# A graph network on one core: VectorE's tables for later layers moved behind the first diagonals, the first power cut to one column, the last tiles taken one at a time

**Profile.** The page is one execution under the profiler, slowest core; times in us unless marked ns, Lnnn a source line. Parts: engine busy times, 40 slices in busy tenths (PEclk is TensorE's granted clock), DMA queues, the critical chain, the costliest instruction groups (busy, mean ns, idle before and its releaser), DMA issues.

```text
span 857.7 us, 15728 instructions
## 1 busy us (share of the span) xinstructions
PE 802.1 (94%) x5203; PEld 559.7 (65%) x5203; DVE 456.1 (53%) x1450; ACT 217.6 (25%) x321; POOL 76.3 (9%) x134
## 2 busy tenths in 40 slices
PE   8877778888999999999999999999999999989996
PEld 4433344444554555546555446998989998989996
DVE  7999999999732112123121222267676876343222
ACT  2799999852300101010000000011111111000000
POOL 2000000002000000000000000123233222011000
PEclk6899999999999999999999999999999999999999
DMA  8000000001000000240100024103112252122110
GB/s 203 21 2 1 1 1 2 1 4 20 26 25 7 25 25 10 68 96 1 31 5 20 25 56 117 31 21 89 31 50 72 62 130 68 37 78 74 49 47 24
DMA packets 37693, 35.48 MB, mean 41 GB/s; under 512 B 3591, under 2 KB 37560, under 8 KB 37635
## 3 DMA queue, kind: packets, MB, share of 16 engines
q1 hardware_dynamic: 37221, 34.51, 15.6%
q10 hardware_dynamic: 414, 0.20, 0.1%
HBM read 19.77 MB, written 14.46 MB: 40 GB/s over the span
## 4 chain that ended last, share of the span: by engine, by line
PE 69%; DVE 25%; issue 3%; ACT 2%; POOL 1%; DVEq 0%; ACTq 0%; SPq 0%; POOLq 0%
PE P L1256 29%; PE P L1266 26%; DVE SX L852 14%; DVE lohot L849 4%; PE P L1322 4%; PE P L1377 3%; PE P L1305 2%; PE P L1230 1%; ACT AT L667 1%; DVE SX L1106 1%; DVE B L1100 1%; PE P L1193 1%; DVE SX L1035 1%; PE P L1365 1%; DVE stats L1042 1%
## 5 line engine op out<-in xcount | busy, mean ns | idle before, releaser
L1266 PE MATMUL P<-SX,AT 125*125 125x256 f16 x2500 | 278.4, 274 | 2.2 <-DVE SX L1035 2.2
L1266 PEld LDWEIGHTS P<-SX,AT 125*125 (+1 forms) x2500 | 275.3, 137 | 3.8 <-issue 2.4
L1256 PE MATMUL P<-AT,SX 125*128 (+2 forms) x1400 | 269.8, 352 | 0.3 <-DVE SX L902 0.3
L1256 PEld LDWEIGHTS P<-AT,SX 125*128 125x128 f16 x1400 | 127.6, 97 | 135.1 <-DVE SX L902 0.4
L1230 PE MATMUL P<-SX,lohot 128*128 128x500 f16 x548 | 148.8, 401 | 36.9 <-DVE SX L852 19.3
L852 DVE TENSOR_SCALAR SX<-SX 128x500 f16<-128x500 f16 x548 | 149.3, 349 | 1.3 <-PE P L1230 0.9
L1230 PEld LDWEIGHTS P<-SX,lohot 128*128 128x128 f16 x548 | 76.5, 145 | 108.5 <-issue 89.6
L967 DVE SCALAR_TENSOR_TENSOR SX<-P,tabs,SX 125x256 f16<-125x256 f32 (+1 forms) x50 | 20.9, 478 | 129.7 <-ACT SX L699 129.7
L667 ACT ACTIVATE AT<-P 128x1000 f16<-128x1000 f32 x79 | 78.2, 990 | 31.5 <-PE P L1230 31.5
L699 ACT ACTIVATE SX<-P,tabs 125x256 f16<-125x256 f32 (+1 forms) x50 | 19.8, 475 | 243.5 <-PE P L1322 243.5
L672 ACT ACTIVATE P<-zero 128x1000 f32<-128x1000 f32 x75 | 75.5, 1007 | 7.1 <-ACT AT L667 0.4
(11 more groups left out here) (158 smaller groups left out, 386.6 us busy)
## 6 DMA issues: line engine op xcount, KB each, us to landing
SX<-xparts SPq DMA_DIRECT2D x15, 448.0 KB
SX<-in_x SPq DMA_DIRECT2D x12, 448.0 KB
xparts<-SX SPq DMA_DIRECT2D x10, 448.0 KB
base<-SX SPq DMA_DIRECT2D x25, 112.0 KB
SX<-base SPq DMA_DIRECT2D x6, 448.0 KB
out<-SX SPq DMA_DIRECT2D x12, 224.0 KB
xparts<-SX SPq DMA_DIRECT2D x23, 112.0 KB
SX<-xparts SPq DMA_DIRECT2D x15, 52.0 KB
```

What stands on the lines that cost most here:

```text
L1256: last = pe.matmul(P[:, 2 * (k % 2) + h, 0:nt * TR], lhs, rhs, start=first and u == 0 and a == 0, stop=final and u == n - 1 and a == 1)
L1266: last = pe.matmul(P[0:TR, bank + j // 2, (j % 2) * D:(j % 2 + 1) * D], lhs, rhs, start=first and u == 0 and a == 0 and j % 2 == 0, stop=f ...
```

**Starting point.**

- time, median of 3 runs (lowest to highest): 857.68 us (857.44 to 859.85)
- the profiled execution's own time: 859.56 us
- its span in the trace: 857.7 us
- PE busy: 802.1 us (94%)
- DVE / ACT / POOL busy: 456.1 / 217.6 / 76.3 us
- granted PE clock, 205 to 250 us and 825 to 851 us: 1.00
- a tile's evacuation in layers 3 and 4 (L1035), mean: 474 ns
- a tile's normalisation (L1029), mean: 419 ns
- rstd power on two columns / one column (L591), mean: 723 / 572 ns
- L579 on 4 / 5 / 14 columns: 1132 / 1207 / 2744 ns
- last stores, DMA queues busy: about 855.6 to 857.2 us

**Reference program.**

```python
def gcn(h, W, b):                       # three of these, the first two with relu
    xw   = h @ W
    dinv = rsqrt(deg + 1)
    agg  = segment_sum(xw[src] * (dinv[src] * dinv[dst])[:, None], dst)
    return agg + (dinv * dinv)[:, None] * xw + b

x = layernorm(x + gcn(relu(gcn(relu(gcn(x, W1, b1)), W2, b2)), W3, b3))
sparse = top32_of_each_row(x @ W_neigh)            # the rest of a row is zero
neigh  = segment_sum(sparse[src], dst) / maximum(deg, 1)[:, None]
out    = layernorm(x + x @ W_self + neigh)
```

**Change tried.** POWERS gets a first piece of one column, so that L579 runs on 1, 3, 5 and 14 columns; the copy of the later degree columns stands one tile further back in VectorE's order. The split of W2 and W3 and the degree tables stand in a function that VectorE calls after the diagonals of chunk 0. In chunks 4 and 6 of layer 4 the third and the fourth tile are units of their own, the fourth in PSUM bank 6; evacuation, statistics, rstd, normalisation and store go by these units, and VectorE's and GpSimd's layer 4 is written out instead of looped.

```diff
 SUMS = (((4, 21),), ((1, 4), (21, 24)), ((0, 1), (24, 25)))
-POWERS = ((1, 5), (5, 10), (10, 24))
+POWERS = ((1, 2), (2, 5), (5, 10), (10, 24))
+
+EARLY = 5
...
+def units(i):
+
+
+    nt = chunk(i)[1]
+    return [*pairs(nt)[:-1], (2, 3), (3, 4)] if i >= 4 and i % 2 == 0 else pairs(nt)
+
+
+def units_before(i):
+
+    return sum(len(units(c)) for c in range(i))
...
+    APART = 6
...
             for n, (a, b) in enumerate(POWERS):
-                pool.wait_ge(s_degc, min(n + 1, 2))
+                pool.wait_ge(s_degc, 1 if b <= EARLY else 2)
                 pool.tensor_tensor(dinv[:, a:b], deg[:, a:b], mhalf[:, a:b], ALU.pow).then_inc(s_pow, 1)
...
-            def layer4(i, k):
-                finish_rstd(chunk(i)[1], PAIRS + pairs_before(i))
-
-            chunks(pool, layer4)
+            for i in range(NC):
+                finish_rstd(units(i), PAIRS + units_before(i))
...
-                for a, b in pairs(nt):
+                for a, b in units(i):
                     sp.wait_ge(s_ln, NT + first_of(i) + b)
...
             dve.wait_ge(s_dcol, 1)
-            c = POWERS[0][1]
+            c = EARLY
             dve.tensor_scalar(deg[:, 1:c], P[0:TR, DB, 1:c], 1.0, None, ALU.add).then_inc(s_degc, 1)
             dve.wait_ge(s_diag, 1)
...
             for n, t in enumerate(ORDER):
                 if n == 1:
+                    dve.wait_ge(s_pow, 2)
+                if n == FIRST - 1:
                     dve.wait_ge(s_dcol, 2)
                     dve.tensor_scalar(deg[:, c:NT - 1], P[0:TR, DB + 1, c:NT - 1], 1.0, None,
                                       ALU.add).then_inc(s_degc, 1)
...
-            link(dve.tensor_scalar(W2p[:, :, 0, :], W[:, :, D:2 * D], WS, None, ALU.mult))
-            link(dve.scalar_tensor_tensor(W2p[:, :, 1, :], W[:, :, D:2 * D], WS, W2p[:, :, 0, :],
-                                          ALU.mult, ALU.subtract))
-
-            for k in range(HB):
-                last = dve.tensor_scalar(W3p[k][:, 0, :], W3[:, k, :], WS, None, ALU.mult)
-            link(last)
-            for k in range(HB):
-                last = dve.scalar_tensor_tensor(W3p[k][:, 1, :], W3[:, k, :], WS, W3p[k][:, 0, :],
-                                                ALU.mult, ALU.subtract)
-            link(last)
-
             dve.tensor_reduce(blocksel[:, :], ident.rearrange("p (q t) -> p t q", q=4)[:, 0:NT, :],
                               axis=mybir.AxisListType.X, op=ALU.add)
 
-            link(dve.tensor_scalar(rdeg, deg, WS, None, ALU.mult))
-            link(dve.reciprocal(rdeg, rdeg))
-            link(dve.tensor_scalar(rneigh, deg, -1.0, 1.0, ALU.add, ALU.max))
-            link(dve.reciprocal(rneigh, rneigh))
-            link(dve.tensor_scalar(rdeg1, rdeg, 1.0 / WS1, None, ALU.mult))
-            dve.sem_inc(s_rd, 1)
             dve.wait_ge(s_sdt, 1)
...
+            def later_tables():
+
+                link(dve.tensor_scalar(W2p[:, :, 0, :], W[:, :, D:2 * D], WS, None, ALU.mult))
+                link(dve.scalar_tensor_tensor(W2p[:, :, 1, :], W[:, :, D:2 * D], WS, W2p[:, :, 0, :],
+                                              ALU.mult, ALU.subtract))
+
+                for k in range(HB):
+                    last = dve.tensor_scalar(W3p[k][:, 0, :], W3[:, k, :], WS, None, ALU.mult)
+                link(last)
+                for k in range(HB):
+                    last = dve.scalar_tensor_tensor(W3p[k][:, 1, :], W3[:, k, :], WS, W3p[k][:, 0, :],
+                                                    ALU.mult, ALU.subtract)
+                link(last)
+
+                link(dve.tensor_scalar(rdeg, deg, WS, None, ALU.mult))
+                link(dve.reciprocal(rdeg, rdeg))
+                link(dve.tensor_scalar(rneigh, deg, -1.0, 1.0, ALU.add, ALU.max))
+                link(dve.reciprocal(rneigh, rneigh))
+                link(dve.tensor_scalar(rdeg1, rdeg, 1.0 / WS1, None, ALU.mult))
+                dve.sem_inc(s_rd, 1)
+
             def layer1(i, k):
                 n = chunk(i)[1] * TR
                 b = 2 * (k % 2)
@@ -986,6 +1005,9 @@
                 dve.tensor_tensor(hT[:, 1, :, 0:n], P[:, b:b + 2, 0:n], hT[:, 0, :, 0:n],
                                   ALU.subtract).then_inc(s_z, 1)
                 diagonals(i)
+                if k == 0:
+
+                    later_tables()
                 dve.wait_ge(s_w1x, i + 1)
                 rectify(i, 4, 0)
...
-            def normalise(i, k, before, bank, scale, ready, apart=False):
+            def normalise(i, k, before, bank, scale, ready, parts, apart=False):
...
-                for h, (a, b) in enumerate(pairs(nt)):
+                for h, (a, b) in enumerate(parts):
                     ready(h)
                     for j in range(a, b):
-                        last = dve.scalar_tensor_tensor(ring_tile(k, j),
-                                                        P[0:TR, bank + j // 2, (j % 2) * D:(j % 2 + 1) * D],
+                        p, side = (APART, 0) if (a, b) == (3, 4) else (bank + j // 2, j % 2)
+                        last = dve.scalar_tensor_tensor(ring_tile(k, j), P[0:TR, p, side * D:(side + 1) * D],
                                                         scale[:, bass.ds(t0 + j, 1)], ring_tile(k, j),
                                                         ALU.mult, ALU.add)
...
                     else:
-                        dve.wait_ge(s_used, 3 * NC * NC + 2 * NC * (i - 1) + NC * (h + 1))
+                        dve.wait_ge(s_used, 3 * NC * NC + 4 * NC + NC * (units_before(i) - units_before(3) + h + 1))
 
                 dve.wait_ge(s_xr[k % 2], len(ROWS) * (16 * (4 - k % 2) + 8 * (i + 2 - k % 2)))
-                normalise(i, k, PAIRS + pairs_before(i), 4 if k == 2 else 2 * ((3 * NC + k) % 2), rneigh, ready, k >= 2)
-
-            chunks(dve, layer4)
+                normalise(i, k, PAIRS + units_before(i), 4 if k == 2 else 2 * ((3 * NC + k) % 2), rneigh, ready,
+                          units(i), k >= 2)
+
+            for i in range(NC):
+                layer4(i, i if i < 3 else 3 + (i - 3) % 2)
...
                             lhs = AT[0:TR, bass.ds(t * AC + (t0 + j) * TR, TR)]
+                            b, side = (APART, 0) if l == 3 and tiles == (3, 4) else (bank + j // 2, j % 2)
                             for a in range(2):
                                 rhs = X[0:TR, bass.ds(t * 2 * D + a * D, D)]
 
 
-                                last = pe.matmul(P[0:TR, bank + j // 2, (j % 2) * D:(j % 2 + 1) * D],
-                                                 lhs, rhs, start=first and u == 0 and a == 0 and j % 2 == 0,
+                                last = pe.matmul(P[0:TR, b, side * D:(side + 1) * D],
+                                                 lhs, rhs, start=first and u == 0 and a == 0 and side == 0,
...
-                    for tiles in pairs(CT):
-                        pe.wait_ge(s_aev, PAIRS + pairs_before(i - 1))
+
+                    for tiles in units(k):
+                        pe.wait_ge(s_aev, PAIRS + (units_before(2) + 2 * (i - 3) if k == 3
+                                                   else units_before(3) + 3 * (i - 4)))
                         aggregate(i, k, 3, lambda q: None, tiles=tiles)
```

More of the change, by code:

```diff
@@ L530, in _ @@
                 if i + 2 < NC:
-                    sp.wait_ge(s_out[i % 2], PER * sum(len(pairs(chunk(c)[1])) for c in range(i % 2, i + 1, 2)))
+                    sp.wait_ge(s_out[i % 2], PER * sum(len(units(c)) for c in range(i % 2, i + 1, 2)))
                     load_ring(i + 2, base_dram)
             for r in range(2):
-                sp.wait_ge(s_out[r], PER * sum(len(pairs(chunk(c)[1])) for c in range(r, NC, 2)))
+                sp.wait_ge(s_out[r], PER * sum(len(units(c)) for c in range(r, NC, 2)))
         @block.gpsimd
@@ L582, in _, with finish_rstd @@
                                ALU.pow).then_inc(s_pow, 1)
-            def finish_rstd(nt, before):
-                for h, (a, b) in enumerate(pairs(nt)):
+            def finish_rstd(parts, before):
+                for h, (a, b) in enumerate(parts):
                     pool.wait_ge(s_mv, before + h + 1)
@@ L613, in _ @@
                 if i != 1:
-                    finish_rstd(chunk(i)[1], pairs_before(i))
+                    finish_rstd(pairs(chunk(i)[1]), pairs_before(i))
                 if i + 1 < NC:
@@ L617, in _ @@
                 if i == 0:
-                    finish_rstd(chunk(1)[1], pairs_before(1))
+                    finish_rstd(pairs(chunk(1)[1]), pairs_before(1))
                 take_off(i)
@@ L1063, in layer3 @@
                     dve.wait_ge(s_xb, c + 1)
-                    normalise(c, kc, pairs_before(c), 2 * ((2 * NC + kc) % 2), dinv, lambda h: None)
+                    normalise(c, kc, pairs_before(c), 2 * ((2 * NC + kc) % 2), dinv, lambda h: None,
+                              pairs(chunk(c)[1]))
                 def base(j):
@@ L1223, in _ @@
                         pe.wait_ge(s_sums[i], 16 * 3 * len(SUMS[i]))
```

(4 more changed lines are left out.)

**Outcome.** Change in run time: -0.32%.

The changed kernel takes 855.96 us, the median of 13 runs (854.41 to 856.83); the kernel before, run beside it, 859.30 us (13 runs, 857.42 to 860.12). The ratio is 0.9968, with a 95% interval of 0.9959 to 0.9976: 2.75 us less (2.1 to 3.5), worked out on 859.30 us. The 13 times of the kernel before lie in two groups, 857.4 to 857.7 us and 859.3 to 860.1 us, and no trace here shows where these part; the three runs known before had two in the lower group. Six of the 13 are in the lower group, so its median is the lowest time of the upper one. The medians differ by 3.34 us, but one run more in the lower group would have made that 1.6 us less; the 2.75 us of the ratio are used here. Both profiled executions are of the upper part: 859.56 us with a span of 857.7 us before, 856.59 us with 854.8 us after.

A forecast was written before the change was run, and what follows sets the result against it. TensorE was taken to bound the kernel from 211 to 850.85 us. Gains of 1.1 us at the start, 1.4 us in the end chain and 0.4 us from the store sum to 2.9 us: 854.8 us, range 853.6 to 856.3.

The forecast's parts named there:

- the start of layer 1: Start of layer 1: of the gains from the power and the tables, about 1.1 us stays after the relu's loss.
- TensorE bounds the kernel, and only its waits and its end can be won.: From 211 to 850.85 us TensorE has hardly a gap; only its few waits and what follows its last product can be won.
- The first power: 0.3 us: Start of layer 1: one column takes about 0.6 us instead of 1.13 us, so TensorE's gap of about 0.3 us goes.
- the degree products just ahead allow no more: Start of layer 1: the degree products ahead of the first scaled tile limit the power's gain to about 0.3 us.
- The tables: 1.4 us sooner at the first weight product: First weight product, waiting 1.67 us for diagonals: about 3.8 us of tables moves away, TensorE goes on some 1.4 us sooner.
- The relu gives 0.3 to 0.6 us back: Relu of chunk 0, behind the moved tables: VectorE reaches it 0.3 to 0.6 us after TensorE has finished.
- The end: 1.4 us of chain and 0.4 us of store: After TensorE's last product: one tile instead of two saves about 1.4 us, the half-size last store perhaps 0.4 us more.
- The way to the other side, slower products on one tile: Two chunks' 200 single-tile products run some 20 ns slower each than alternating ones, 4 us; the time ends at 858.8 us.
- The time of 854.8 us and the chance of 0.60 for more than 0.3%: Whole kernel: 854.8 us; chances 0.60 faster by over 0.3%, 0.35 within 0.3%, 0.05 slower by over 0.3%.

The follow-up runs named there:

- the parts alone: The kernel before with one part each: tables moved behind chunk 0's diagonals, 0.9984; first power on one column, 859.10 us; layer 4 units, written out, 0.9971.

**Why the prediction was wrong: the base of its time and the size of two terms.**

The main cause of the measured gain is shown in parts: 1.63 us come from the end, where one tile instead of two stands behind TensorE's last product, and 1.27 us from two waits of TensorE at the start of layer 1. In between 0.09 us is lost. The traces of before and after give 2.81 us in all, the comparison of times 2.75 us (2.1 to 3.5).

The step that failed is the base: the forecast took 2.9 us from 857.68 us, and 13 runs of the same kernel have a median of 859.30 us. Two terms of the sum were mis-sized as well: the start of layer 1 was put at 1.1 us and gave 1.27 us, and the end was put at 1.8 us and gave 1.63 us. These two misses cancel, so it is partly luck that the sum of 2.9 us lies so near 2.81 us.

**TensorE bounds the kernel, and only its waits and its end can be won.** The bound held: between the next operand's product in layer 1 and the last evacuation the kernel took 608.29 us before and 608.38 us after. The word "only" left out the clock, which had been read at 1.00 from 205 to 250 us and from 825 to 851 us alone. In the kernel before it is 0.50, the lower level of 1.2 GHz, from 763 to 766 us, shortly behind a wait of TensorE of 2.2 us at the turn to layer 4 that ends at 761.63 us. In these 3 us 20 products start, in the 3 us from 767 us on 33; an estimate from these counts is 1.2 us lost. All seven traces show such a stretch there, so it explains no difference between the kernels; it is time that was left.

**The first power: 0.3 us, and "the degree products just ahead allow no more".** This step was mis-sized. The gain is 0.46 us, both in the change and with the power cut alone; the power of one column took 0.66 us where that of four took 1.13 us. The bound was read from the recorded end of the last degree product, and the next product now starts 0.14 us ahead of that end. The Trainium skill, in Perfetto Trace Analysis, section Tensor Engine Instruction (MATMUL, LD_WEIGHTS), says that the profiler estimates the end of a TensorE instruction and does not observe it; this overlap of 0.14 us agrees. A gap between starts is therefore the safer measure.

**The tables: 1.4 us sooner at the first weight product.** It held: with the tables behind the diagonals the wait for the diagonals went from 1.67 to 0.28 us, and the stretch got 1.39 us shorter, in the change and with the tables moved alone.

**The relu gives 0.3 to 0.6 us back.** It held, at the upper end: the moved tables stand ahead of the relu, the next operand's product got a wait of 0.46 us, and the stretch is 0.58 us longer, since 0.1 us of overlap went too. With the split of W3 and the degree tables put behind the relu the wait was gone and the product came 0.51 us sooner, so it was the place of the tables, and not the relu itself. The sum at the start was 1.27 us instead of the 1.1 us predicted, by the larger gain of the power.

**The end: 1.4 us of chain and 0.4 us of store.** The mechanism held, and the chain was put too high. From the start of the last evacuation to the end of the last normalisation it went from 3.95 to 2.71 us, 1.24 us; measured from the recorded end of the last product it is 1.35 us. One tile costs more than half of two: evacuation, statistics and normalisation take 0.48, 0.43 and 0.41 us for one tile and 0.88, 0.75 and 0.73 us for two. From there to the end of the span it went from 2.75 to 2.36 us, 0.39 us, with spans known to 0.1 us. Halving the store saved only 0.39 us of 2.75 us, so by these two numbers an estimate of about 2.0 us would not depend on the size (2.36 less 0.39). The Trainium skill, in DMA: Bandwidth & Descriptors, section Anatomy of one DMA, splits the time of a transfer issued by GpSimd into a fixed part of about 2.0 us and one that grows with the bytes; the fixed part of these stores, issued by SyncE, agrees with that.

**The way to the other side, slower products on one tile.** It did not happen: 5.46 us for the last tile alone, 10.98 us for a pair. No run shows the 20 ns a product that this way was priced with. Writing out VectorE's and GpSimd's loops of layer 4 with all tiles still in pairs left the time as it was (ratio 1.0004, 0.9995 to 1.0013).

**The time of 854.8 us and the chance of 0.60 for more than 0.3%.** Here the prediction failed. Its base of 857.68 us was the median of three runs, two of which lay in the lower of two groups of times. That was an unlucky draw: of the 47 runs of the kernel before on record 15 took less than 858 us. The changed kernel took 855.96 us, 1.16 us above the forecast and inside the range given. And a sum of 2.9 us is 0.34% of the time, beside a bound of 0.30%: the measured 0.32% (0.24 to 0.41) doesn't decide on which side of the bound the change lies. The chances should have been close to even between these two.

What stays open: what parts the two groups of times. Of the 34 runs of the kernel before whose mean granted clock is on record, the nine below 858 us have 0.984 or 0.988, and no other run has either value; so the groups seem to go with the clock, but no trace of the kernel before is of the lower group. The stretch from layer 1 to the last evacuation differs by up to 0.6 us among the kernels (608.04 to 608.62 us). One wait of TensorE in it, ahead of transposes of normalised tiles at about 598 us, is 0.74 to 0.92 us in the three traces with layer 4 looped and 1.13 to 1.15 us in the four with it written out; why was not followed. The ratios of the parts alone (0.9984 and 0.9971) would give 0.45% together, more than the 0.32% of the whole, but their intervals reach about 0.1% to either side. By the traces the three parts alone save 1.01, 0.47 and 1.60 us, 3.08 us together against 2.81 us for the whole; this one wait makes 0.23 us of the difference, as against the kernel before it changes by -0.18, -0.06 and +0.23 us in the parts and by +0.22 us in the whole.

**What to carry to other kernels.**

Behind the last product of the bounding engine, make the last piece of work as small as the engine ahead allows: here one tile instead of two took 1.24 us from a chain of 3.95 us and 0.39 us from the store, without slower products. Work that is taken from ahead of one wait should be checked against the next wait of the same engine: 3.8 us moved behind the diagonals won 1.39 us there and gave 0.58 us back at the relu. Where the sum of the gains is near the spread of the kernel's own times, read it from the differences of starts inside one trace, and take the base from many runs. Read the granted clock over the whole stretch that one engine bounds: here it was read at the two ends, and the 0.50 lay between.

**What the runs showed of the hardware.**

GpSimd's power has a large fixed part here, by an estimate from these numbers about 0.5 us: 663 ns for one column, 1132 ns for four and 2744 ns for fourteen, on 125 partitions. So four times fewer columns saved 0.47 us of 1.13 us.
